# A Householder step rearranged on four engines: `v_col` early, grid pivots on GpSimd, the diagonal in batches, the column product before the row product

## The chip, the cores and the metric

The kernel runs on all 8 cores of one Trainium2 chip. Each core holds 16 of the 128 batch entries and does everything else (the eigenvectors too) on its own; the cores don't talk. The time is the device time of the slowest core, in microseconds. The engines are named as the profile names them: PE (TensorE matmul; PEld is its weight load), DVE (VectorE), ACT (ScalarE), POOL (GpSimd), SP (SyncE).

## What is computed

`x` has shape (128, 128, 128), `adj` is a 128 x 128 graph. Two pre-norm blocks with a residual follow each other:

```
deg = sum(A, 0) + sum(A, 1) - diag(A)
L_norm = d^-1/2 (diag(deg) - A) d^-1/2
U = eigenvectors of L_norm                      # 128 x 128
x = x + U · MLP(Uᵀ · relu(layernorm(x)))        # block 1
h = relu(layernorm(x)); two graph convolutions; four LSTMs over windows of 1 to 4
x = x + h                                       # block 2
```

The eigenvectors take more than half of the time, as they are one long chain on one 128 x 128 matrix. This case is about their first stage, the reduction of L_norm to tridiagonal form.

## The kernel before

The first stage is a loop of 126 Householder steps, k = 0 to 125. At step k the part of matrix A from column w = k + 1 on is still full; step k removes one row and column. Each engine has its own written-out instruction list, and semaphores tie them together. An instruction list is worked off in order, so what waits holds up everything behind it on its engine.

One step runs like this. PE copies the current column `x_col` into a row over all partitions (bank 0). ACT takes the root of its squared norm (`sigma`, line 599) and copies the row to SBUF twice (`x_row`, line 600, and `v_row`, line 604). DVE forms `inv_sigma` (line 1262), `beta`, `den`, the first entry of `v_row` (1269), the Householder vector `v_col` and `tau` (1272). As soon as A is written, PE computes the row product x·A (bank 1) and then the column product A·x (bank 2), and when `v_col` is there, the row v·A (bank 3). DVE reduces the row product against `v_row` to the scalar `m_col` (1276), forms `q_col`, and from it and ACT's `y_scaled` (609) the next step's `x_col`. PE can start the next row with that, while DVE still updates the matrix: `k_col`; B = (v·A) tx - A; `tu` from `pab` (ACT, 611); A = `x_row_tau` tu - B, where `x_row_tau` comes from ACT (615). Beside this, POOL makes `ab` (427), `neg_e2` (430) and `tx` (432), and then the diagonal entry of the tridiagonal matrix (438, 441), which waits for ACT's `p_beta` (613).

The matrix then has to be searched for eigenvalues. A Sturm recurrence on a grid of 16 shifts per partition runs along with the loop: row j of it is pivot_j = (d_j - shift) + neg_e2 / pivot_(j-1). Before the change POOL writes d_j - shift (`shifted_diagonal`, line 419), and DVE does the reciprocal (1194) and the multiply-add, spread over two calls of `grid_step` in a step, from step 5 on, five rows behind the loop. In step 3 POOL catches up the first five shifted diagonals at once. Rows not done in the loop are done behind it.

Between its real work PE multiplies ones into bank 7 (`keep_warm`, listed in columns) after the row, after the two products and after v·A. Small one-off jobs (weight scaling, layer-norm statistics, transposes, masks) are hung into certain steps by `setup_act`, `setup_tensor`, `setup_dve`, `radius_setup` and `mask_level`. DVE's `scalar_tensor_tensor` goes through one helper, so all of these stand at line 1091, as all matmuls stand at 770.

## Time and profile before

| what | us |
|---|---|
| median of 3 runs (578.76 to 580.59) | 580.21 |
| the profiled execution | 579.38 |
| its span on the slowest core (575.6 to 577.7) | 577.7 |
| DVE busy | 501.7 (87%) |
| PE busy | 465.0 (80%) |
| ACT busy | 307.4 (53%) |
| POOL busy | 257.1 (45%) |
| chain that ended last: DVE / PE / issue / POOL | 52% / 33% / 6% / 5% |

The page cuts the span into 40 slices of 14.4 us; a digit is the busy share in tenths, and PEclk the clock granted to PE. The loop of steps runs from 10 to 308 us, slices 1 to 22.

```profile
PE   8798999899999999999994867300009899999995
PEld 3565655566666555556662753200004756445563
DVE  5799999999999999999998999999998484776665
ACT  3677776677777666666662247300001235876653
POOL 4567777766777666777776303105503000000000
PEclk9889999999999999999997559655558999999998
```

In a row of the timeline the first number is the start in us from the beginning of the span, the second the duration. A bracket at the end tells how long the engine sat idle before that row and what released it. DVE and ACT overlap their own instructions a little, so a start is often earlier than the end of the row above.

### The profile page before, as it was taken

How to read it: one execution, taken by the hardware profiler on the slowest of the kernel's cores; microseconds unless marked ns; L12 is line 12 of the kernel's file. 1: busy time of each engine (PE TensorE's matmuls, PEld its weight loads, DVE VectorE, ACT ScalarE, POOL GpSimd, SP SyncE). 2: the span in 40 equal slices, each digit the busy share in tenths (PEclk: the TensorE clock that was granted, in tenths of full speed). 3: DMA queues.
4: the chain of work that ended last, by engine and by line, in shares of the span. 5: the costliest groups of instructions: out<-in, count | busy, mean ns of one | idle time of the engine just before them, and what ended most of it. 6: DMA issues, size and time to landing. Idle time of an engine off the chain costs nothing.

```text
span 577.7 us, 11806 instructions; the slowest of 8 cores (575.6 to 577.7 us)
## 1 busy us (share of the span) xinstructions
PE 465.0 (80%) x2678; PEld 288.3 (50%) x2678; DVE 501.7 (87%) x3130; ACT 307.4 (53%) x1255; POOL 257.1 (45%) x888
## 2 busy tenths in 40 slices
PE   8798999899999999999994867300009899999995
PEld 3565655566666555556662753200004756445563
DVE  5799999999999999999998999999998484776665
ACT  3677776677777666666662247300001235876653
POOL 4567777766777666777776303105503000000000
PEclk9889999999999999999997559655558999999998
DMA  6300000000000000000000000000000000000002
GB/s 163 82 1 2 2 2 3 1 2 2 1 2 2 2 1 2 2 2 2 3 2 1 1 2 1 0 1 1 1 1 1 0 2 1 0 2 0 2 0 74
DMA packets 6111, 5.30 MB, mean 9 GB/s; under 512 B 244, under 2 KB 5016, under 8 KB 6040
## 3 DMA queue, kind: packets, MB, share of 16 engines
q1 hardware_dynamic: 6040, 4.54, 2.9%
q8 instruction: 21, 0.34, 0.3%
q14 instruction: 50, 0.41, 0.3%
HBM read 3.49 MB, written 1.05 MB: 8 GB/s over the span
## 4 chain that ended last, share of the span: by engine, by line
DVE 52%; PE 33%; issue 6%; POOL 5%; ACT 1%; DVEq 1%; POOLq 0%; ACTq 0%
PE bank L770 33%; DVE work L1091 19%; DVE step_cols L1091 8%; DVE grid_pivots L1091 3%; DVE work L1365 3%; DVE work L1367 3%; DVE work L1272 2%; DVE grid_recip L1194 2%; DVE work L1423 1%; DVE work L1262 1%; POOL late_cols L432 1%; POOL late_cols L427 1%; DVE m_cols L1276 1%; DVE v_row L1269 1%; POOL work L441 1%
## 5 line engine op out<-in xcount | busy, mean ns | idle before, releaser
L770 PE MATMUL bank<-ones,warm_weights 128*128 128x512 f16 (+1 forms) x841 | 232.5, 363 | 65.4 <-DVE work L1091 64.4
L770 PEld LDWEIGHTS bank<-work 128*128 128x128 f32 x1050 | 151.7, 194 | 106.5 <-DVE work L1091 94.8
L770 PE MATMUL bank<-work 128*128 128x1 f32 (+46 forms) x1050 | 187.7, 279 | 15.0 <-DVE work L1091 10.4
L770 PEld LDWEIGHTS bank<-ones,warm_weights 128*128 128x128 f16 x841 | 97.6, 129 | 91.7 <-issue 70.0
L1091 DVE SCALAR_TENSOR_TENSOR work<-work 128x10 f32<-128x10 f32 (+6 forms) x421 | 95.3, 264 | 11.0 <-ACT work L748 10.5
L609 ACT ACTIVATE step_cols<-bank,ident_tiny,step_cols 128x1 f32<-128x1 f32 x126 | 44.3, 351 | 32.9 <-PE bank L770 30.5
L441 POOL TENSOR_SCALAR work<-work 128x1 f32<-128x1 f32 x126 | 50.3, 399 | 13.9
L419 POOL TENSOR_SCALAR grid_pivots<-grid,work 128x16 f32<-128x16 f32 x127 | 37.7, 297 | 24.3 <-POOL work L441 21.9
L606 ACT ACTIVATE step_cols<-below,work 128x1 f32<-128x1 f32 x126 | 37.1, 295 | 19.8 <-DVE work L1262 16.5
L770 PE MATMUL bank<-H,split_weights 128*128 128x256 f16 (+2 forms) x198 | 47.6, 396 | 0.0
L739 ACT ACTIVATE work<-bank,bias_cols,sign_tmp 128x256 f32<-128x256 f32 (+2 forms) x66 | 36.9, 628 | 14.3 <-PE bank L770 14.0
L427 POOL TENSOR_SCALAR late_cols<-work 128x1 f32<-128x1 f32 x126 | 37.5, 297 | 15.3 <-DVE work L1091 11.4
L615 ACT ACTIVATE normal_turned<-work 128x126 f32<-128x126 f32 (+62 forms) x126 | 44.0, 349 | 0.0
L432 POOL TENSOR_SCALAR late_cols<-work 128x1 f32<-128x1 f32 x126 | 37.1, 294 | 12.0
L599 ACT ACTIVATE step_cols<-bank 128x1 f32<-128x1 f32 x126 | 21.6, 171 | 37.9 <-PE bank L770 37.6
L1091 DVE SCALAR_TENSOR_TENSOR work<-bank,late_cols,work 128x126 f32<-128x126 f32 (+62 forms) x126 | 34.9, 277 | 5.3 <-POOL late_cols L432 3.4
L669 ACT ACTIVATE small<-small 128x1 f32<-128x1 f32 x1 | 0.2, 203 | 71.9 <-DVE small L1466 71.9
L1091 DVE SCALAR_TENSOR_TENSOR work<-normal_turned,step_cols,work 128x126 f32<-128x126 f32 (+62 forms) x126 | 34.8, 276 | 0.3
L611 ACT ACTIVATE step_cols<-bank,late_cols 128x1 f32<-128x1 f32 x126 | 31.9, 253 | 2.9 <-POOL late_cols L427 2.6
L613 ACT ACTIVATE step_cols<-bank,work 128x1 f32<-128x1 f32 x126 | 32.7, 260 | 0.6 <-DVE m_cols L1276 0.6
L1091 DVE SCALAR_TENSOR_TENSOR grid_pivots<-grid_recip,work,grid_pivots 128x16 f32<-128x16 f32 x127 | 31.6, 249 | 1.4 <-DVE grid_recip L1194 0.5
L770 PEld LDWEIGHTS bank<-H,split_weights 128*128 128x128 f16 x198 | 20.6, 105 | 23.0 <-issue 1.0
(345 smaller groups left out, 922.3 us busy)
## 6 DMA issues: line engine op xcount, KB each, us to landing
X<-in_x_dram SPq DMA_DIRECT2D x2, 512.0 KB, 8.6
out_dram<-X SPq DMA_DIRECT2D x4, 256.0 KB, 3.1
w<-in_L_gnn_W_dram SPq DMA_DIRECT2D x2, 64.0 KB
wg<-in_L_gnn_Wg_dram SPq DMA_DIRECT2D x2, 64.0 KB
adj_s<-in_adj_dram SPq DMA_DIRECT2D x1, 64.0 KB, 2.0
bias_rows<-in_L_gnn_b_dram SPq DMA_DIRECT2D x2, 0.5 KB
bias_rows<-in_L_gnn_bg_dram SPq DMA_DIRECT2D x2, 0.5 KB
bias_rows<-in_L_gnn_bih_dram SPq DMA_DIRECT2D x1, 8.0 KB
```

What stands on the lines that cost most here:

```text
L419: pool.tensor_scalar(grid_pivots[:, j * GRID:(j + 1) * GRID], grid[:, :], -1.0, d_row[:, j:j + 1], ALU.mult, ALU.add).then_inc(grid_shifte ...
L427: pool.tensor_scalar(ab, A[:, w:w + 1], beta, None, ALU.mult).then_inc(ab_ready, 1)
L432: pool.tensor_scalar(tx, V[:, k:k + 1], tau, None, ALU.mult).then_inc(tx_ready, 1)
L441: pool.tensor_scalar(d_row[:, k + 1:k + 2], quads[:, k:k + 1], inv_sigma, inv_sigma, ALU.mult, ALU.mult).then_inc(tri_element, 1)
L606: A_.activation(inv_below, below[:, w:w + 1], ACT.Copy, scale=inv_sigmas[:, k:k + 1]).then_inc(inv_below_ready, 1)
L609: A_.activation(y_scaled, bank[2][:, 0:1], ACT.Identity, bias=ident_tiny[:, w + 1:w + 2], scale=inv_below).then_inc(ysc_ready, 1)
L611: A_.activation(pab, bank[2][:, 0:1], ACT.Identity, bias=ab).then_inc(pab_ready, 1)
L613: A_.activation(p_beta, bank[1][:, w:w + 1], ACT.Copy, scale=betas[:, k:k + 1]).then_inc(p_beta_ready, 1)
L615: A_.activation(x_row_tau[:, w + 1:N], x_row[:, w + 1:N], ACT.Copy, scale=taus[:, k:k + 1]).then_inc(xrt_ready, 1)
L739: A_.activation(unit(gate_slot[a][gi], z), unit(bank[4 * a + gi], z), GATE_FUNC[gi], bias=bias_cols[:, c:c + 1], scale=1.0 if p == 1 else ...
L770: return T.matmul(dst, lhsT, rhs, start=kw.get("start", True), stop=kw.get("stop", True))
L1091: return D.scalar_tensor_tensor(dst, in0, scalar, in1, op0, op1)
```

## The change

- `v_col` is computed right after `beta`, ahead of `den`. The first entry of the row is corrected in `x_row` itself, so the copy `v_row` and its wait go; ACT makes `neg_e2` in its place.
- POOL forms a whole grid row (two dependent instructions) at the start of a step, and DVE only the reciprocal, once a step, between `tu` and the update of A. The rows run five behind the loop from step 5 on; rows 121 to 127 are done behind it.
- The diagonal entries are formed in batches of four, two steps' lists sharing the work.
- `tu` waits for `pab`, and the update of A for `x_row_tau`. ACT makes `p_beta` last.
- PE does the column product ahead of the row product, and waits in addition for `p_beta` of the step before, which reads the bank that is overwritten.
- Fewer columns of filler (`warm_plan`).

```diff
-GRID_FROM, GRID_LAG, COUNT_ROWS = 5, 2, 8
+GRID_LAG, COUNT_ROWS, DIAG_BATCH = 5, 8, 4
+GRID_ROWS = STEPS - GRID_LAG
...
-WARM_AFTER_ROW, WARM_AFTER_PROD, WARM_AFTER_AV = (512, 128), (512,), (512, 512)
-LATE_STEPS, WARM_AFTER_LATE_ROW = 40, (512, 512, 128)
+def warm_plan(k):
+    if k < 40:
+        return (512,), (), (512, 512)
+    if k < 60:
+        return (512, 128), (128,), (512, 512)
+    return (512, 512), (256,), (512, 512)
...
-            def shifted_diagonal(j):
-                gp.wait_ge(grid_ready, 1)
-                gp.wait_ge(tri_element, j + 1)
-                pool.tensor_scalar(grid_pivots[:, j * GRID:(j + 1) * GRID], grid[:, :], -1.0, d_row[:, j:j + 1],
-                                   ALU.mult, ALU.add).then_inc(grid_shifted, 1)
+            def diag_batch(part, first, count, batch):
+                quad = quads[:, first:first + count]
+                if part == 0:
+                    gp.wait_ge(p_beta_ready, first + count)
+                    pool.tensor_tensor(quad, m_row[:, first:first + count], p_betas[:, first:first + count], ALU.subtract).then_inc(quads_ready, 1)
+                    pool.tensor_tensor(inv_squares[:, 0:count], inv_sigmas[:, first:first + count],
+                                       inv_sigmas[:, first:first + count], ALU.mult).then_inc(quads_ready, 1)
+                else:
+                    gp.wait_ge(quads_ready, 2 * (batch + 1))
+                    pool.tensor_tensor(d_row[:, first + 1:first + 1 + count], quad, inv_squares[:, 0:count], ALU.mult).then_inc(diag_ready, 1)
+
+
+            def grid_row(j):
+                pivot = grid_pivots[:, j * GRID:(j + 1) * GRID]
+                if j == 0:
+                    gp.wait_ge(grid_ready, 1)
+                    gp.wait_ge(first_diag_copied, 1)
+                    pool.tensor_scalar(pivot, grid[:, :], -1.0, d_row[:, 0:1], ALU.mult, ALU.add).then_inc(grid_pivot, 1)
+                    return
+                gp.wait_ge(diag_ready, (j - 1) // DIAG_BATCH + 1)
+                gp.wait_ge(grid_recip_ready, j)
+                then_pool(pool.tensor_scalar(grid_next_part[:, :], grid_recip[:, :], neg_e2[:, j - 1:j], d_row[:, j:j + 1],
+                                             ALU.mult, ALU.add))
+                pool.tensor_tensor(pivot, grid_next_part[:, :], grid[:, :], ALU.subtract).then_inc(grid_pivot, 1)
+
+            def shift_rows(first, end):
+                pool.tensor_tensor(grid_pivots[:, first * GRID:end * GRID].rearrange("p (k s) -> p k s", s=GRID),
+                                   d_row[:, first:end].unsqueeze(2).to_broadcast([N, end - first, GRID]),
+                                   grid[:, :].unsqueeze(1).to_broadcast([N, end - first, GRID]), ALU.subtract).then_inc(tail_shifted, 1)
 
             for k in range(STEPS):
                 w, beta, tau = k + 1, betas[:, k:k + 1], taus[:, k:k + 1]
 
+                if k >= GRID_LAG:
+                    grid_row(k - GRID_LAG)
                 gp.wait_ge(beta_ready, k + 1)
                 gp.wait_ge(a_ready, k + 1)
                 pool.tensor_scalar(ab, A[:, w:w + 1], beta, None, ALU.mult).then_inc(ab_ready, 1)
-
-                gp.wait_ge(row_copied, k + 1)
-                pool.tensor_scalar(neg_e2[:, k:k + 1], x_rows[k % 2][:, N:N + 1], -1.0, -TINY, ALU.mult, ALU.add).then_inc(row_used, 1)
                 gp.wait_ge(tau_ready, k + 1)
                 pool.tensor_scalar(tx, V[:, k:k + 1], tau, None, ALU.mult).then_inc(tx_ready, 1)
-                if k == GRID_FROM - 2:
-                    for j in range(k + 1):
-                        shifted_diagonal(j)
-
-                gp.wait_ge(p_beta_ready, k + 1)
-                pool.tensor_tensor(quads[:, k:k + 1], m_cols[:, k % 2:k % 2 + 1], p_beta, ALU.subtract).then_inc(quad_ready, 1)
-                gp.wait_ge(quad_ready, k + 1)
-                inv_sigma = inv_sigmas[:, k:k + 1]
-                pool.tensor_scalar(d_row[:, k + 1:k + 2], quads[:, k:k + 1], inv_sigma, inv_sigma, ALU.mult, ALU.mult).then_inc(tri_element, 1)
-                if k >= GRID_FROM - 2:
-                    shifted_diagonal(k + 1)
+                batch, part = divmod(k - DIAG_BATCH, DIAG_BATCH)
+                if batch >= 0 and part < 2:
+                    diag_batch(part, batch * DIAG_BATCH, DIAG_BATCH, batch)
                 if 0 <= k - MASKS_AT < 4 * LEVELS:
                     mask_level(*divmod(k - MASKS_AT, 4))
+
+            gp.wait_ge(diag_ready, STEPS // DIAG_BATCH)
+            shift_rows(GRID_ROWS, STEPS - 1)
+            last_batch = STEPS // DIAG_BATCH
+            for part in range(2):
+                diag_batch(part, last_batch * DIAG_BATCH, STEPS % DIAG_BATCH, last_batch)
+            gp.wait_ge(diag_ready, last_batch + 1)
+            shift_rows(STEPS - 1, N - 1)
...
                 A_.copy(x_row[:, w:N + 1], bank[0][:, w:N + 1]).then_inc(row_copied, 1)
                 if k == STEPS:
                     break
-                if w + 1 < N:
-                    A_.copy(v_row[:, w + 1:N], bank[0][:, w + 1:N]).then_inc(v_row_copied, 1)
+                A_.activation(neg_e2[:, k:k + 1], bank[0][:, N:N + 1], ACT.Copy, scale=-1.0, bias=-TINY)
                 act.wait_ge(inv_sigma_ready, k + 1)
                 A_.activation(inv_below, below[:, w:w + 1], ACT.Copy, scale=inv_sigmas[:, k:k + 1]).then_inc(inv_below_ready, 1)
                 act.wait_ge(col_psum, k + 1)
@@ -609,10 +639,10 @@
                 A_.activation(y_scaled, bank[2][:, 0:1], ACT.Identity, bias=ident_tiny[:, w + 1:w + 2], scale=inv_below).then_inc(ysc_ready, 1)
                 act.wait_ge(ab_ready, k + 1)
                 A_.activation(pab, bank[2][:, 0:1], ACT.Identity, bias=ab).then_inc(pab_ready, 1)
-                act.wait_ge(m_ready, k + 1)
-                A_.activation(p_beta, bank[1][:, w:w + 1], ACT.Copy, scale=betas[:, k:k + 1]).then_inc(p_beta_ready, 1)
                 act.wait_ge(tau_ready, k + 1)
                 A_.activation(x_row_tau[:, w + 1:N], x_row[:, w + 1:N], ACT.Copy, scale=taus[:, k:k + 1]).then_inc(xrt_ready, 1)
+                act.wait_ge(m_ready, k + 1)
+                A_.activation(p_betas[:, k:k + 1], bank[1][:, w:w + 1], ACT.Copy, scale=betas[:, k:k + 1]).then_inc(p_beta_ready, 1)
                 setup_act(k)
...
+                warm_row, warm_prod, warm_av = warm_plan(k)
+                keep_warm(*warm_row)
+                if k > 0:
+                    pe.wait_ge(p_beta_ready, k)
                 pe.wait_ge(a_ready, k + 1)
+                if k < STEPS:
+                    mm(bank[2][:, 0:1], A, x_col).then_inc(col_psum, 1)
                 mm(bank[1][:, w:N], x_col.to_broadcast([N, N]), A[:, w:N]).then_inc(prod_psum, 1)
                 if k == STEPS:
                     break
-                mm(bank[2][:, 0:1], A, x_col).then_inc(col_psum, 1)
-                keep_warm(*WARM_AFTER_PROD)
+                keep_warm(*warm_prod)
                 pe.wait_ge(v_ready, k + 1)
                 mm(bank[3][:, w:N], V[:, k:k + 1].to_broadcast([N, N]), A[:, w:N]).then_inc(av_psum, 1)
-                keep_warm(*WARM_AFTER_AV)
+                keep_warm(*warm_av)
                 setup_tensor(k)
...
+            def grid_step(k):
+                j = k - GRID_LAG
+                if j < 0:
+                    return
+                dve.wait_ge(grid_pivot, j + 1)
+                D.reciprocal(grid_recip[:, :], grid_pivots[:, j * GRID:(j + 1) * GRID]).then_inc(grid_recip_ready, 1)
+                if j % COUNT_ROWS == 0 and j > 0:
+                    count_grid(j // COUNT_ROWS - 1)
+
+
+            def grid_tail(j):
+                pivot = grid_pivots[:, j * GRID:(j + 1) * GRID]
+                dve.wait_ge(grid_recip_ready, j)
+                stt(pivot, grid_recip[:, :], neg_e2[:, j - 1:j], pivot, ALU.mult, ALU.add).then_inc(grid_pivot, 1)
+                if j < N - 1:
+                    dve.wait_ge(grid_pivot, j + 1)
+                    D.reciprocal(grid_recip[:, :], pivot).then_inc(grid_recip_ready, 1)
...
-                tau, v_col, m_col = taus[:, k:k + 1], V[:, k:k + 1], m_cols[:, k % 2:k % 2 + 1]
+                tau, v_col, m_col = taus[:, k:k + 1], V[:, k:k + 1], m_row[:, k:k + 1]
                 dve.wait_ge(norm_ready, k + 1)
                 D.reciprocal(inv_sigma, sigma).then_inc(inv_sigma_ready, 1)
                 dve.wait_ge(row_copied, k + 1)
                 stt(beta.bitcast(I32), alpha.bitcast(I32), SIGN_BIT, sigma.bitcast(I32),
                     ALU.bitwise_and, ALU.bitwise_or).then_inc(beta_ready, 1)
                 dve.wait_ge(beta_ready, k + 1)
+                stt(v_col, ident[:, w:w + 1], beta, x_col, ALU.mult, ALU.add).then_inc(v_ready, 1)
                 den_done = ops(stt(den, alpha, beta, norm2, ALU.mult, ALU.add))
-                dve.wait_ge(v_row_copied, k + 1)
-                D.tensor_tensor(v_row[:, w:w + 1], alpha, beta, ALU.add).then_inc(v_row_ready, 1)
-                stt(v_col, ident[:, w:w + 1], beta, x_col, ALU.mult, ALU.add).then_inc(v_ready, 1)
+                D.tensor_tensor(alpha, alpha, beta, ALU.add).then_inc(v_row_ready, 1)
                 after(den_done)
                 D.reciprocal(tau, den).then_inc(tau_ready, 1)
                 radius_setup(k, 0)
                 dve.wait_ge(prod_psum, k + 1)
                 dve.wait_ge(v_row_ready, k + 1)
-                D.tensor_tensor_reduce(scratch[:, w:N], p_rowx[:, w:N], v_row[:, w:N], 1.0, 0.0,
+                D.tensor_tensor_reduce(scratch[:, w:N], p_rowx[:, w:N], x_row[:, w:N], 1.0, 0.0,
                                        ALU.mult, ALU.add, m_col).then_inc(m_ready, 1)
                 dve.wait_ge(tau_ready, k + 1)
                 dve.wait_ge(inv_below_ready, k + 1)
                 q_done = ops(stt(q_col, x_col, tau, inv_below, ALU.mult, ALU.mult))
-                grid_step(k, True)
                 dve.wait_ge(ysc_ready, k + 1)
                 after(q_done)
                 dve.wait_ge(m_ready, k + 1)
@@ -1286,12 +1311,13 @@
                 dve.wait_ge(av_psum, k + 1)
                 k_done = ops(stt(k_col, p_av[:, w:w + 1], beta, m_col, ALU.mult, ALU.add))
                 dve.wait_ge(tx_ready, k + 1)
-                ops(stt(B[:, w + 1:N], p_av[:, w + 1:N], tx, A[:, w + 1:N], ALU.mult, ALU.subtract))
+                b_done = ops(stt(B[:, w + 1:N], p_av[:, w + 1:N], tx, A[:, w + 1:N], ALU.mult, ALU.subtract))
                 after(k_done)
-                dve.wait_ge(xrt_ready, k + 1)
+                dve.wait_ge(pab_ready, k + 1)
                 tu_done = ops(stt(tu, tx, k_col, pab, ALU.mult, ALU.subtract))
                 grid_step(k)
                 after(tu_done)
+                dve.wait_ge(xrt_ready, k + 1)
                 stt(A[:, w + 1:N], x_row_tau[:, w + 1:N], tu, B[:, w + 1:N], ALU.mult, ALU.subtract).then_inc(a_ready, 1)
                 radius_setup(k, 1)
...
-            for _ in grid_next:
-                pass
-            dve.wait_ge(grid_pivot, N - 1)
+            for j in range(GRID_ROWS, N):
+                if j == GRID_ROWS:
+                    dve.wait_ge(tail_shifted, 1)
+                if j == STEPS - 1:
+                    dve.wait_ge(tail_shifted, 2)
+                grid_tail(j)
```

`quad_ready`, `row_used`, `tri_element`, `grid_shifted` and `v_row_copied` go; `quads_ready`, `diag_ready`, `first_diag_copied` and `tail_shifted` come in their place. `x_row` is one of two alternating rows.

## Rows read from the trace of the kernel before

**Rows 1.** Windows of the loop, line 1262 alone: stretch, its us, DVE busy (steps), PEclk, DMA share, GB/s

```profile
10.04:25.44 15.40, 0.79 (x5) 0.99 0.58 158
25.44:34.79 9.35, 0.48 (x3) 0.65 0.00 1
34.79:124.37 89.58, 5.46 (x36) 1.00 0.01 2
124.37:306.33 181.96, 12.47 (x81) 1.00 0.01 2
```

**Rows 2.** Timeline, DVE, step 78: start us, duration us, engine, line, operation, out<-in

```profile
202.51 0.15 DVE L1262 RECIPROCAL work<-step_cols 128x1 f32<-128x1 f32 x1
...
203.18 0.21 DVE L1276 CUSTOM_DVE_ANT_0 work<-bank,v_row 128x49 f32<-128x49 f32 x1
...
203.34 0.22 DVE L1091 SCALAR_TENSOR_TENSOR step_cols<-work,step_cols 128x1 f32<-128x1 f32 x1
...
203.67 0.22 DVE L1091 SCALAR_TENSOR_TENSOR work<-step_cols,m_cols 128x1 f32<-128x1 f32 x1
...
203.94 0.26 DVE L1091 SCALAR_TENSOR_TENSOR work<-bank,late_cols,work 128x48 f32<-128x48 f32 x1
204.27 0.23 DVE L1091 SCALAR_TENSOR_TENSOR step_cols<-late_cols,step_cols 128x1 f32<-128x1 f32 x1
...
204.60 0.26 DVE L1091 SCALAR_TENSOR_TENSOR work<-normal_turned,step_cols,work 128x48 f32<-128x48 f32 x1
204.78 0.15 DVE L1262 RECIPROCAL work<-step_cols 128x1 f32<-128x1 f32 x1
```

**Rows 3.** Timeline, ACT, the same step: `y_scaled`, `x_row_tau`, the next step's root

```profile
203.29 0.35 ACT L609 ACTIVATE step_cols<-bank,ident_tiny,step_cols 128x1 f32<-128x1 f32 x1 [0.30 <-PE bank L770]
...
203.83 0.34 ACT L615 ACTIVATE normal_turned<-work 128x48 f32<-128x48 f32 x1
204.40 0.17 ACT L599 ACTIVATE step_cols<-bank 128x1 f32<-128x1 f32 x1 [0.24 <-PE bank L770]
```

**Rows 4.** Timeline, PE's weight loads: two products of A, then the next row

```profile
202.64 0.52 PEld L770 LDWEIGHTS bank<-work 128*128 128x128 f32 x4 [0.29 <-DVE work L1091]
...
203.94 0.30 PEld L770 LDWEIGHTS bank<-work 128*128 128x128 f32 x2 [0.36 <-DVE work L1091]
```

**Rows 5.** Timeline in the LSTM, where a PE load waits for two semaphores

```profile
501.40 0.43 DVE L1618 TENSOR_SCALAR H<-work 128x512 f16<-128x512 f32 x1
...
501.94 0.13 PEld L770 LDWEIGHTS bank<-H,split_weights 128*128 128x128 f16 x2 [0.46 <-issue]
```

**Rows 6.** Timeline, DVE, step 9, with 117 columns left

```profile
37.83 0.28 DVE L1276 CUSTOM_DVE_ANT_0 work<-bank,v_row 128x118 f32<-128x118 f32 x1
...
38.03 0.22 DVE L1091 SCALAR_TENSOR_TENSOR step_cols<-work,step_cols 128x1 f32<-128x1 f32 x1
...
38.34 0.22 DVE L1091 SCALAR_TENSOR_TENSOR work<-step_cols,m_cols 128x1 f32<-128x1 f32 x1
...
38.60 0.33 DVE L1091 SCALAR_TENSOR_TENSOR work<-bank,late_cols,work 128x117 f32<-128x117 f32 x1
38.97 0.22 DVE L1091 SCALAR_TENSOR_TENSOR step_cols<-late_cols,step_cols 128x1 f32<-128x1 f32 x1
...
39.25 0.33 DVE L1091 SCALAR_TENSOR_TENSOR work<-normal_turned,step_cols,work 128x117 f32<-128x117 f32 x1
```

**Rows 7.** Timeline, DVE, step 4: B, with the idle time before it

```profile
24.61 0.34 DVE L1091 SCALAR_TENSOR_TENSOR work<-bank,late_cols,work 128x122 f32<-128x122 f32 x1 [2.37 <-POOL late_cols L432]
```

**Rows 8.** Source view of lines 441 and 419: duration ns min/median/max, first and last start

```profile
L441 POOL TENSOR_SCALAR work<-work x126: 334/394/516, 12.0 to 308.2; 128x1 f32<-128x1 f32 x126
...
L419 POOL TENSOR_SCALAR grid_pivots<-grid,work x127: 272/294/433, 21.6 to 308.8; 128x16 f32<-128x16 f32 x127
```

**Rows 9.** Timeline behind the loop: POOL and DVE at the same time

```profile
310.69 2.07 POOL L467 TENSOR_TENSOR level_masks<-level_masks,work 128x896 f32<-128x896 f32 x1
310.85 1.94 DVE L1091 SCALAR_TENSOR_TENSOR grid_pivots<-grid_recip,work,grid_pivots 128x16 f32<-128x16 f32 x1
```

More of the change, by code:

```diff
@@ L160, in build_program @@
         step_cols = sb("step_cols", [N, 12])
-        sigma, inv_below, y_scaled, den, p_beta, q_col, pab, k_col, tu = (step_cols[:, i:i + 1] for i in range(9))
+        sigma, inv_below, y_scaled, den, q_col, pab, k_col, tu = (step_cols[:, i:i + 1] for i in range(8))
         late_cols = sb("late_cols", [N, 3])
@@ L210, in build_program @@
         R, weighted, peak = sb("R", [N, N]), sb("weighted", [N, N]), sb("peak", [N, N])
[L211 removed]
+        m_row, p_betas = sb("m_row", [N, N]), sb("p_betas", [N, N])
+        inv_squares, grid_next_part = sb("inv_squares", [N, DIAG_BATCH]), sb("grid_next_part", [N, GRID])
         edge_pivots, edge_recip = sb("edge_pivots", [N, 2 * SHIFTS]), sb("edge_recip", [N, SHIFTS])
@@ L1176, in radius_setup @@
                     dve.wait_ge(first_diag, 1)
[L1177 to L1197 removed]
+                    D.tensor_copy(d_row[:, 0:1], bank[6][:, N:N + 1]).then_inc(first_diag_copied, 1)
+            def grid_step(k):
[13 more added lines that the diff above has]
+                    D.reciprocal(grid_recip[:, :], pivot).then_inc(grid_recip_ready, 1)
             def count_grid(i):
@@ L1206, in _ @@
             grid_counted = [0]
-            grid_next, grid_at = grid_ops(), [0]
-            def grid_step(k, catch_up=False):
-                if k >= GRID_FROM and grid_at[0] + (1 if catch_up else 0) <= k - GRID_LAG:
-                    grid_at[0] = next(grid_next)
             radius_done = [0]
```

28 lines of the change are left out of this document (4 added, 24 removed).

## The prediction

> **What bounds the kernel now.** I read the page's chain of waits first. DVE leads it and PE comes second, and the longest part of the span is the loop of 126 reduction steps, in which the slices of the page show DVE as full as it gets. Then I cut the loop into four stretches with the windows view restricted to the first DVE instruction of a step, line 1262, whose count is the number of steps [rows 1]: 5 steps in 15.40 us, 3 in 9.35, 36 in 89.58 (2.49 each), 81 in 181.96 (2.25 each). Third, the timeline of single engines inside one step: late, with 48 columns left [rows 2 to 4], and early, with 117 [rows 6].
>
> The late step shows who is last. From the reciprocal at 202.51 to the next at 204.78 is 2.27 us, and nearly all of it is DVE issuing one instruction after another. Two starts are late because of ACT. `x_col` at 203.67 [rows 2] starts when ACT's `y_scaled` ends (203.29 + 0.35 [rows 3]) and also stands behind a grid reciprocal. `tu` at 204.27 starts 0.33 after B; it waits for ACT's `x_row_tau` (203.83 + 0.34 = 204.17 [rows 3]), though `tu` doesn't read it. PE isn't last here. It starts the two products of a step at 202.64 [rows 4], row product first, and the DVE reduction that reads the row product (203.18) follows DVE's own order. `y_scaled` needs the column product and starts 0.65 after PE's first load.
>
> Outside the ordinary step one thing stands out. In step 4 DVE sits 2.37 us [rows 7]: POOL was told in step 3 to shift five diagonals, blocked on a grid made only in step 4, and did all five before `ab` and `tx`. PE ran dry, its granted clock fell, and steps 5 to 7 ran at a mean of 0.65 of the full 2.4 GHz [rows 1].
>
> **The change part by part.**
>
> *The stall of step 4.* POOL now forms one grid row a step from step 5 on, when the grid and the first diagonal are long there, and nothing is batched up in front of `tx`. The 2.37 us go. The rest of steps 0 to 4 is 13.03 us, 2.61 each; with the loop worked out below and the radius work partly hidden I take 2.55, so 15.40 becomes 12.75: gain 2.65. Steps 5 to 7 should cost what their neighbours do, 3 x 2.46 = 7.4 for 9.35: gain 1.95.
>
> *DVE's list.* Gone in each step: the 16-wide multiply-add of the grid (to POOL) and the grid reciprocal between `q_col` and `x_col`; the reciprocal now takes the multiply-add's place between `tu` and A. `x_col` can follow `q_col` after 0.26 (0.22 and a handover of 0.04) in place of 0.33: 0.07. `tu` waits for `pab`, which ACT makes before `x_row_tau`. A DVE instruction of A's width (0.26) lets the next start after 0.18 [rows 2], 0.08 before its end, so B to `tu` falls from 0.33 to 0.18: 0.15. `tu` to A stays at 0.33, with one 16-wide instruction between as before. Against that, `v_col` goes ahead of `den`, so `tau` waits for `den`'s result: about 0.06. By DVE's order alone the late step would be 2.27 - 0.07 - 0.15 + 0.06 = 2.11. The early step [rows 6] likewise: 0.31 to 0.26 and 0.37 to 0.25 (0.33 - 0.08), so -0.05 and -0.12.
>
> *PE's order, the part that speaks against the change.* After A is written PE now does the column product, then the row product. Two loads cost 0.30 and four cost 0.52 [rows 4], so a product adds 0.22. One product with 49 columns answers 0.46 after its first load (203.94 to 204.40, where ACT's root starts) [rows 3, 4]; the row product as second of two therefore answers after 0.46 + 0.22 = 0.68, where 0.65 is the measured figure when the second has one column. The width adds 0.03 for 49 columns, so 0.72 for 118, and up to 0.78 with the rounding of that small difference; I take 0.75. The winner is `y_scaled`, which gets slack it can't use; the loser is the reduction `m`, behind which `x_col`, `k_col`, B, `tu` and A are queued.
>
> *An added wait.* PE must see `p_beta` of the step before (long there) as well as A. Where PE waits for two semaphores the trace has it start 0.11 after the last of them (501.40 + 0.43 to 501.94 [rows 5]); on one it is 0.05 (203.67 + 0.22 to 203.94 [rows 2, 4]). I take 0.11. Bounds: 0.05, if the order in which the two waits are taken spares the late one, and 0.11.
>
> *The loop that results.* A written, PE products, `m`, `q_col`, `x_col`, B, `tu`, next A. Late: `m` to A was 203.18 to 204.60, 1.42; less 0.07 and 0.15 is 1.20; plus A's own 0.26, the wait 0.11 and PE 0.68: 2.25. Early: 1.42 (37.83 to 39.25 [rows 6]) - 0.05 - 0.12 = 1.25; plus 0.33 + 0.11 + 0.75 = 2.44. So this loop, which was hidden until now, is longer than DVE's order (2.11) and binds; DVE would idle some 0.14 in front of `m`. Steps 44 to 124 have 83 to 3 columns, 43 on average: 2.24 x 81 = 181.2 for 181.96, gain 0.8. Steps 8 to 43 average 101 columns: 2.39 by the loop if row statistics and set-up work hide in DVE's new idle time, 2.49 as now if none does; the middle, 2.44 x 36 = 87.8 for 89.58, gain 1.8.
>
> *POOL and ACT.* POOL loses `neg_e2` (to ACT, in the place of the `v_row` copy) and the two-scalar diagonal product (0.39 median, 0.33 to 0.52 [rows 8]) except in batches, and gains two dependent 16-wide instructions ahead of `ab` and `tx`. Their price isn't in the trace: the first is bounded by the two-scalar form (0.33 to 0.52; I take 0.39), the second by the 16-wide form (0.27 to 0.43; 0.29) [rows 8]. They close a second loop: grid reciprocal 0.25, 0.39, 0.29, `ab` and `tx` at 0.29 each, B to `tu` 0.18, on to the reciprocal 0.15, sum 1.84, plus five handovers of 0.04 to 0.11: 2.04 to 2.39, middle 2.2. That is just under the 2.25, so I cost it at nothing; its cover is 0.05 a step. The batches stand behind `tx`, where the next step's first POOL instruction waits for the reciprocal anyway.
>
> *Tail.* One more grid row falls behind the loop, a multiply-add with its handover: +0.35.
>
> *Fewer filler columns.* 1,536 a step for 2,176 up to step 39, 1,792 for 2,688 up to 59, then 2,304. At full clock they hide nothing and I cost them at nothing; see the third rival.
>
> Sum: -2.65 - 1.95 - 0.8 - 1.8 + 0.35 = -6.85, on a profiled 579.38: 572.5. The median of the runs, 580.21, is 0.8 above that execution, so 573.5.
>
> **Rivals.**
>
> *PE's answer isn't last.* If the row product comes back earlier than I add up, or the two waits cost nothing, DVE's order binds: 2.10 in place of 2.24 over 81 steps (11 us) and 2.38 in place of 2.44 over 36 (2 us): 561. For it: 0.14 is a thin margin. Against: every term of the loop is a measured one.
>
> *POOL's loop binds.* At 2.36, near its upper end, steps 44 to 124 cost 0.12 more each, 10 us: 583; from 2.33 on the kernel is slower than before. For it: POOL and DVE already hold each other up where both read two tensors: the grid's multiply-add, elsewhere about 0.25, took 1.94 beside POOL's 2.07 [rows 9]. POOL's new subtraction is such an instruction, every step. Against: it has 16 columns, not 896. The Trainium skill (SBUF — State Buffer, Who interferes with whom) says a DVE instruction with two SBUF inputs and a GpSimd instruction that reads SBUF take turns on one port, each holding it to its end. By that rule, with which rows 9 agree, each meeting costs up to one of the 0.29, and at one meeting a step this rival's 583 would be the result.
>
> *PE's clock falls.* Three steps at a mean clock of 0.65 cost 1.95 over their price. With fewer filler columns and the same waits PE is idle more. One such stretch is hidden in the error; from four on the kernel is slower than before; ten give 593. For it: the clock did fall at the one gap of rows 7. Against: PE had been idle over 2 us there, and it ran at 1.00 through all 117 steps after [rows 1]. The Trainium skill (TensorE: Matmul & The Clock Gate, Part 1: The HAM clock gate) calls the slow clock the default, which activity releases; by that rule taking filler away is the wrong direction.
>
> *The stall stays*, because POOL still meets an unready grid: 4.6 back, 578.
>
> **How the numbers follow.** Forecast 0.45, PE not last 0.20, POOL's loop 0.17, clock 0.12, stall or another small loss 0.06. The range 560 to 585 takes in the first three and the last, and leaves out most of the clock's. Faster by over 0.3% (about what a measurement of this kernel can tell from no change) is under 578.5: forecast, first rival and a little of the second, 0.67. Within it: part of the second and the last, 0.13. Slower: the rest, 0.20.
>
> **What would show it.** DVE idle in front of the reduction that reads the row product (line 1276 now) released by PE, 0.1 to 0.2 in nearly every step: right; none, and a step of 2.1: first rival. Idle in front of B or the grid reciprocal released by POOL: second. PEclk under 1.00 between step 5 and the end of the loop: third. The step-4 gap gone in any case. I would be wrong altogether if the time came from behind the loop, which I leave unchanged.

## The result, and the profile after

The changed kernel is slower: 585.61 us (median of 4 runs) against 579.98 for the kernel before on the same chip, a ratio of 1.0094 with a 95% interval of 1.0078 to 1.011 (the kernel before has one run more here than in the table ahead). The forecast was 573.5, range 560 to 585, with a chance of 0.67 for faster. In some executions of any of these kernels the cores of a whole die run at a lower clock and take 8 to 12 us longer, as in one of the four here (597.16, left out of the ratio; the other three took 584.8 to 586.1) and in most on the second chip below, where runs are read by the cores that this spared, called undisturbed. The profiled execution took 585.1 us. Its cores don't agree (the five left out took 578.1 to 580.5):

```profile
core 0: 583.4 us, clock 0.892
...
core 4: 582.9 us, clock 0.889
...
core 7: 577.5 us, clock 0.922
```

Before, all eight lay between 575.6 and 577.7. So there are two things to explain: why core 7, the best, gained nothing, and why cores 0 and 4 lost 5 to 6 us more. The windows view answers both. The same four stretches as in [rows 1], first of core 0, then of core 7, line 1289 (the first DVE instruction of a step; 1262 before) alone:

```profile
10.04:23.18 13.14, 0.79 (x5) 1.00 0.68 182
23.18:30.92 7.74, 0.46 (x3) 1.00 0.02 4
30.92:122.83 91.91, 5.51 (x36) 0.94 0.01 1
122.83:312.49 189.66, 13.15 (x81) 0.97 0.01 2
```

```profile
10.04:23.39 13.35, 0.79 (x5) 1.00 0.79 204
23.39:31.12 7.73, 0.46 (x3) 1.00 0.02 4
31.12:121.76 90.64, 5.49 (x36) 1.00 0.00 1
121.76:308.12 186.36, 13.16 (x81) 1.00 0.01 2
```

Column two is the length. On core 7, where the clock stays at 1.00, steps 0 to 7 gained 2.05 and 1.62 us against [rows 1], but steps 8 to 43 lost 1.06 and steps 44 to 124 lost 4.40. On core 0 the clock of PE fell besides (0.94 and 0.97), and the loop took 4.37 us more than on core 7; the rest of its 5.9 us lies behind the loop. All engines of core 0, from 96 to 116 us and in the last steps:

```profile
96.00:116.00 20.00, 18.34 (x86) 12.68 (x86) 17.48 (x120) 12.02 (x61) 10.52 (x41) 0.74 0.01 2
...
300.00:312.00 12.00, 12.00 (x53) 9.03 (x52) 8.09 (x63) 5.97 (x32) 5.19 (x19) 0.50 0.01 1
```

After the stretch and its length come busy us of PE, PEld, DVE, ACT and POOL, then PEclk: 0.74 and 0.50. In the second row PE ran at 1.2 in place of 2.4 GHz all through and was busy all of the 12 us, and it is what the steps wait for: in four of them DVE sits idle in front of `m` for PE, 1.9 us together. Before, no core's clock fell between step 8 and the end of the loop.

Now one late step. Timeline of DVE, core 7, step 79, 48 columns left, the step to hold against [rows 2]:

```profile
203.07 0.22 DVE L1125 SCALAR_TENSOR_TENSOR work<-step_cols,m_row 128x1 f32<-128x1 f32 x1
...
203.80 0.23 DVE L1125 SCALAR_TENSOR_TENSOR work<-normal_turned,step_cols,work 128x48 f32<-128x48 f32 x1
204.01 0.16 DVE L1289 RECIPROCAL work<-step_cols 128x1 f32<-128x1 f32 x1
204.10 0.16 DVE L1125 SCALAR_TENSOR_TENSOR work<-work,step_cols 128x1 int32<-128x1 int32 x1
204.29 0.22 DVE L1125 SCALAR_TENSOR_TENSOR work<-ident,work 128x1 f32<-128x1 f32 x1
204.43 0.21 DVE L1125 SCALAR_TENSOR_TENSOR step_cols<-work 128x1 f32<-128x1 f32 x1
204.56 0.18 DVE L1296 TENSOR_TENSOR work<-work 128x1 f32<-128x1 f32 x1
204.68 0.16 DVE L1298 RECIPROCAL work<-step_cols 128x1 f32<-128x1 f32 x1
204.88 0.21 DVE L1302 CUSTOM_DVE_ANT_0 work<-bank,work 128x48 f32<-128x48 f32 x1
...
205.03 0.22 DVE L1125 SCALAR_TENSOR_TENSOR step_cols<-work,step_cols 128x1 f32<-128x1 f32 x1
205.34 0.22 DVE L1125 SCALAR_TENSOR_TENSOR work<-step_cols,m_row 128x1 f32<-128x1 f32 x1
205.48 0.21 DVE L1125 SCALAR_TENSOR_TENSOR step_cols<-bank,work,m_row 128x1 f32<-128x1 f32 x1
205.61 0.26 DVE L1125 SCALAR_TENSOR_TENSOR work<-bank,late_cols,work 128x47 f32<-128x47 f32 x1
205.78 0.21 DVE L1125 SCALAR_TENSOR_TENSOR step_cols<-late_cols,step_cols 128x1 f32<-128x1 f32 x1
```

And the row that matters of what the kernel before has in the gap of [rows 2] ahead of `m` at 203.18, behind `beta` and `den` and ahead of `v_col` (202.96) and `tau` (203.09):

```profile
202.89 0.15 DVE L1269 TENSOR_TENSOR v_row<-work 128x1 f32<-128x1 f32 x1
```

The gains that were forecast behind `m` are there. `tu` follows B after 0.17 (205.61 to 205.78) in place of 0.33, and no grid reciprocal stands between `q_col` and `x_col`. But `m` starts 0.87 after the step's first reciprocal, where it was 0.67. The sum alpha + beta, which `m` needs as the first entry of the row, was third behind the reciprocal and ended at 203.04, 0.14 ahead of `m`. It is now fourth (line 1296), behind `v_col` and `den`, ends at 204.74, and `m` starts 0.14 behind it. Same handover, one instruction later: that instruction is 0.14 of the 0.20, and small delays of those around it are the rest.

PE's load for the step and ACT's root, same core:

```profile
204.14 0.52 PEld L800 LDWEIGHTS bank<-work 128*128 128x128 f32 x4 [0.44 <-issue]
```

```profile
203.81 0.17 ACT L630 ACTIVATE step_cols<-bank 128x1 f32<-128x1 f32 x1 [0.52 <-PE bank L800]
```

The load starts 0.11 after A ends (203.80 + 0.23), as forecast. `m` follows 0.74 behind the load, 0.06 later than the 0.68 that I gave PE's answer. The sign that the prediction asked for, DVE idle in front of `m` and released by PE, isn't there: on core 7 the profile puts no idle time at this line down to PE in any of the 126 steps. Two loops compete for a late step. One goes through A: A, PE's two products, `m`, `q_col`, `x_col`, B, `tu`, A; it was my forecast. The other goes through the root: `x_col` (203.07) to ACT's root 0.74, to the reciprocal 0.20, to `m` 0.87, to `q_col` 0.15, to `x_col` 0.31, together 2.27. I hadn't added up the second. Its mark is that the reciprocal starts 0.03 after ACT's root ends (203.81 + 0.17 to 204.01); before, that was 0.21 in the late step, as it stood behind A.

On POOL, line 445 (first instruction of a grid row) and line 447 (the second), core 7:

```profile
L445 POOL TENSOR_SCALAR grid_next_part<-grid_recip,work x120: 347/349/433, 25.9 to 308.2; 128x16 f32<-128x16 f32 x120
```

```profile
L447 POOL TENSOR_TENSOR grid_pivots<-grid_next_part,grid x120: 218/222/241, 26.3 to 308.6; 128x16 f32<-128x16 f32 x120
```

Ahead of the first POOL waits for DVE's grid reciprocal (line 1219), 118.0 us in 120 steps or nearly 1 us a step, and `tx` ends 0.37 before B starts.

### The profile page after: what moved, and what is told of

Read it like the earlier page. It is cut to its first block, busy times and chain, and to the rows that moved or that the text cites. A ratio compares the mean times of both kernels' runs of the same rounds, so it can differ in the third digit from the quotient of the medians.

```text
span 583.4 us, 11307 instructions; the slowest of 8 cores (577.5 to 583.4 us)
## 1 busy us (share of the span) xinstructions
PE 453.6 (78%) x2511; PEld 274.1 (47%) x2511; DVE 496.7 (85%) x3010; ACT 314.2 (54%) x1255; POOL 203.5 (35%) x722
## 4 chain that ended last, share of the span: by engine, by line
DVE 56%; PE 35%; issue 7%; ACT 1%; DVEq 1%; POOL 0%; ACTq 0%; POOLq 0%
PE bank L800 35%; DVE work L1125 20%; DVE step_cols L1125 11%; DVE work L1395 3%; DVE work L1397 3%; DVE grid_recip L1219 2%; DVE work L1302 2%; DVE m_row L1302 1%; DVE work L1453 1%; DVE work L1289 1%; DVE work L1296 1%; DVE work L1451 1%; DVEq L1309 1%; DVE work L1298 1%; DVE ln_stats L1579 1%
## 5 line engine op out<-in xcount | busy, mean ns | idle before, releaser
L800 PE MATMUL bank<-ones,warm_weights 128*128 128x512 f16 (+2 forms) x674 | 203.0, 380 | 69.4 <-DVE work L1125 67.7
L800 PE MATMUL bank<-work 128*128 128x1 f32 (+44 forms) x1050 | 181.2, 280 | 31.5 <-DVE work L1125 27.3
L800 PEld LDWEIGHTS bank<-ones,warm_weights 128*128 128x128 f16 x674 | 78.8, 132 | 85.3 <-issue 73.5
L445 POOL TENSOR_SCALAR grid_next_part<-grid_recip,work 128x16 f32<-128x16 f32 x120 | 43.0, 358 | 119.9 <-DVE grid_recip L1219 119.9
L630 ACT ACTIVATE step_cols<-bank 128x1 f32<-128x1 f32 x126 | 21.6, 171 | 58.6 <-PE bank L800 58.1
L643 ACT ACTIVATE normal_turned<-work 128x126 f32<-128x126 f32 (+62 forms) x126 | 42.6, 338 | 0.0
L461 POOL TENSOR_SCALAR late_cols<-work 128x1 f32<-128x1 f32 x126 | 36.5, 290 | 14.3 <-DVE work L1125 13.3
L1125 DVE SCALAR_TENSOR_TENSOR work<-step_cols,m_row 128x1 f32<-128x1 f32 x126 | 27.7, 220 | 11.6 <-DVE step_cols L1125 0.3
L463 POOL TENSOR_SCALAR late_cols<-work 128x1 f32<-128x1 f32 x126 | 35.3, 280 | 5.5 <-DVE work L1298 4.4
L1302 DVE CUSTOM_DVE_ANT_0 work<-bank,work 128x127 f32<-128x127 f32 (+62 forms) x126 | 28.3, 225 | 8.5 <-PE bank L800 2.7
L645 ACT ACTIVATE p_betas<-bank,work 128x1 f32<-128x1 f32 x126 | 31.8, 252 | 0.3 <-DVE m_row L1302 0.2
L1125 DVE SCALAR_TENSOR_TENSOR work<-ident,work 128x1 f32<-128x1 f32 x126 | 27.9, 221 | 4.5
```

The lines of the kernel that those rows point to most:

```text
L445: then_pool(pool.tensor_scalar(grid_next_part[:, :], grid_recip[:, :], neg_e2[:, j - 1:j], d_row[:, j:j + 1], ALU.mult, ALU.add))
L461: pool.tensor_scalar(ab, A[:, w:w + 1], beta, None, ALU.mult).then_inc(ab_ready, 1)
L463: pool.tensor_scalar(tx, V[:, k:k + 1], tau, None, ALU.mult).then_inc(tx_ready, 1)
L643: A_.activation(x_row_tau[:, w + 1:N], x_row[:, w + 1:N], ACT.Copy, scale=taus[:, k:k + 1]).then_inc(xrt_ready, 1)
L645: A_.activation(p_betas[:, k:k + 1], bank[1][:, w:w + 1], ACT.Copy, scale=betas[:, k:k + 1]).then_inc(p_beta_ready, 1)
L800: return T.matmul(dst, lhsT, rhs, start=kw.get("start", True), stop=kw.get("stop", True))
```

## The experiments

Four runs went together on one chip (before: 579.41), four on a second, three on a third (before: 579.47). On the second chip the kernel before took 587.43.

**1. The changed kernel with the filler of before**

```diff
-def warm_plan(k): ...
+def warm_plan(k):
+    return (512, 128) if k < 40 else (512, 512, 128), (512,), (512, 512)
```

> The changed kernel with the filler columns of the kernel before (2,176 a step up to step 39, then 2,688, for 1,536, 1,792 and 2,304). Clock theory: six of eight cores of the changed kernel show a PEclk of 0.5 for 3.4 to 10.2 us between 86 and 119 us, and two for 30.7 us from 300 on, which makes the slowest core 583.4 where the undisturbed one needs 577.5; with the old filler no fall between 40 and 305 us, spans of 577 to 578.5 on all cores, time 579 to 580.5. Rival, the loss is in the order of work alone: 585 stays. If the filler stood in the way of v.A, every step would grow by up to 0.1 (10 us): 590.

580.96 us, ratio 1.0032 (1.0022 to 1.0043); all cores between 577.5 and 578.3. Core 0, steps 8 to 43 and 44 to 124:

```profile
31.12:121.87 90.75, 1.00 0.01 2
121.87:308.27 186.40, 1.00 0.01 2
```

They equal those of core 7 above to 0.11, and so do the first two (13.36 and 7.72). So the step itself is unchanged by the thin filler, and what it cost came by the clock: 4.65 us between the medians, 3.6 by the two ratios to the kernel before on the same chip. Everything else in the change together is 0.3% slower than before.

**2. The kernel before with the new filler plan alone** (the same `warm_plan` as in the changed kernel, nothing else)

> The kernel before with only the filler columns of the changed one. Clock theory: PEclk falls to 0.5 on some cores between 86 and 119 us as there, each fall costs 0.3 us per us of it, and the slowest core is 2 to 5 us longer: 582 to 585. Rival (the falls need the changed order of work too): 579 to 580, or under, as filler sits in front of v.A.

On the second chip, ratio 1.0012 (0.9924 to 1.0099), which settles nothing. The best cores of the profiled execution took 578.9 and 579.4, above all of before (575.6 to 577.7). Four of its ten executions had no disturbed core and took 581.1 to 582.2; five of the kernel before took 578.5 to 579.8. From 96 to 116 us, core 4 (clock 0.896 on the whole) of it:

```profile
96.00:116.00 20.00, 18.09 (x83) 12.99 (x82) 18.57 (x129) 11.95 (x61) 13.86 (x53) 0.74 0.01 2
```

and core 0 of experiment 1:

```profile
96.00:116.00 20.00, 18.14 (x108) 11.21 (x108) 18.57 (x128) 12.96 (x65) 11.05 (x44) 1.00 0.01 2
```

The clock falls in the old order of work too, at the same time as in the changed kernel, and not in the new order with the old filler. Six of its eight cores show a fall to 0.50 here (PEclk 0.66 to 0.92 over the 20 us); all eight of the kernel before show 1.00. It is the filler. Its cost in the old order is about 2 us by the executions named, which are few.

**3. The row product first again** (on experiment 1)

```diff
-                if k < STEPS:
-                    mm(bank[2][:, 0:1], A, x_col).then_inc(col_psum, 1)
                 mm(bank[1][:, w:N], ...).then_inc(prod_psum, 1)
+                if k < STEPS:
+                    mm(bank[2][:, 0:1], A, x_col).then_inc(col_psum, 1)
```

> As old_filler, and the row product ahead of the column product again. The forecast's theory (PE's late answer sets the step): about 0.1 a step at 117 columns and 0.03 to 0.05 at 48 come back, 4 to 6 us. New theory (the sum alpha + beta, now behind v_col and den, reaches the reduction 0.88 us after the step's first reciprocal, where PE's answer is 0.05 to 0.07 earlier or at most level): under 0.03 a step, 0 to 2 us.

580.11 us, ratio 1.001 (1.0001 to 1.002): 0.85 less than experiment 1. The step stays at 2.45 early and 2.27 late, and `m` still starts 0.73 to 0.75 after the load, though PE's answer now comes at least 0.15 earlier (experiment 5). What I took for PE's answer in the changed kernel isn't PE's answer alone. Something else stands at the same place.

**4. alpha + beta early** (on experiment 1)

```diff
-                stt(v_col, ...).then_inc(v_ready, 1)
                 den_done = ops(stt(den, alpha, beta, norm2, ALU.mult, ALU.add))
                 D.tensor_tensor(alpha, alpha, beta, ALU.add).then_inc(v_row_ready, 1)
+                stt(v_col, ...).then_inc(v_ready, 1)
```

> As old_filler, column product first as in the changed kernel, but alpha + beta and den ahead of v_col, as in the kernel before. New theory: the reduction could start 0.14 to 0.18 earlier, but PE's column-first answer is only 0.05 to 0.07 behind that: late steps (48 columns) go from 2.27 to 2.22, early ones (117) stay at 2.46, so 3 to 5 us. The forecast's theory, with PE last in every step: nothing changes, 0 to 1 us.

572.37 us, ratio 0.9876 (0.986 to 0.9893): 8.6 less than experiment 1, for one instruction moved behind two others. Core 7, DVE and PE's load:

```profile
201.07 0.15 DVE L1291 TENSOR_TENSOR work<-work 128x1 f32<-128x1 f32 x1
...
201.46 0.21 DVE L1298 CUSTOM_DVE_ANT_0 work<-bank,work 128x48 f32<-128x48 f32 x1
```

```profile
200.78 0.52 PEld L796 LDWEIGHTS bank<-work 128*128 128x128 f32 x4 [0.22 <-issue]
```

The sum ends at 201.22, 0.24 before `m`: no longer last. `m` now starts 0.68 after the load, exactly PE's answer as forecast, and a late step takes 2.24. In steps 8 to 19 nothing is gained (2.46): there PE's answer, 0.74 after the load, stands as late as the sum did.

**5. Both, the sum early and the row product first**

> Both together. New theory: two gates of nearly the same height stand in front of the reduction, and only with both gone does the step fall: to 2.12 to 2.16 with 48 columns and 2.30 to 2.36 with 117, so 11 to 15 us under old_filler, about 566. Forecast's theory: what row_first alone gives, 4 to 6 us, as the sum doesn't matter. If POOL's chain sets the step (2.2): 5 to 7 us, with idle time of DVE in front of B or the grid reciprocal.

564.71 us, ratio 0.9744 (0.9729 to 0.9759). Core 0, the same two stretches:

```profile
30.18:116.26 86.08, 5.52 (x36) 1.00 0.01 2
116.26:291.95 175.69, 13.16 (x81) 1.00 0.01 2
```

One late step on core 7, the reciprocal of `den` and `m`, then the load:

```profile
201.76 0.15 DVE L1294 RECIPROCAL work<-step_cols 128x1 f32<-128x1 f32 x1
201.84 0.20 DVE L1298 CUSTOM_DVE_ANT_0 work<-bank,work 128x45 f32<-128x45 f32 x1
```

```profile
201.25 0.52 PEld L796 LDWEIGHTS bank<-work 128*128 128x128 f32 x4 [0.21 <-issue]
```

`m` starts 0.59 after the load and 0.07 to 0.08 behind the reciprocal of `den`: now DVE's own order sets `m`, 0.72 behind the step's first reciprocal. The loop through the root closes the step at 2.15 (0.72, then 0.15, 0.35, 0.73 and 0.20): the next reciprocal still starts 0.03 after ACT's root ends. Steps 8 to 19 fall from 2.46 to 2.30, which neither edit did alone. The two edits together, with the filler of before:

| | sum late | sum early |
|---|---|---|
| column product first | 580.96 | 572.37 |
| row product first | 580.11 | 564.71 |

The order of the products is worth 0.85 us while the sum is late and 7.7 once it is early. Neither column alone would tell that.

**6. The kernel before with the column product first**, nothing else. First on the second chip, then on the third:

> The kernel before with only the column product moved ahead of the row product. There alpha + beta is formed before v_col and reaches the reduction in time, so PE's answer should be last: 0.68 after its first load at 48 columns (0.74 at 117) where the reduction now starts after 0.54 to 0.58. Forecast's theory of the PE loop: +0.10 to 0.13 a step late, +0.15 early, 12 to 16 us, 592 to 596. Rival (PE's order is worth nothing anywhere, as row_first in the changed kernel gave 0.9 us): 579 to 581.

> The kernel before with the column product ahead of the row product and nothing else, once more, as the chip of the first run was disturbed (587.43 for the kernel before). From its undisturbed cores: steps 8 to 43 dearer by 0.08 in the widest (m waits for PE, 0.74 after the load against 0.55), steps 81 to 124 cheaper, as B to tu falls from 0.33 to 0.17; spans 2 us shorter: 578. Theory on record in the prediction, that the answer of PE becomes the last event everywhere: 592.

The first run: 585.87 beside 587.43, a ratio of 0.9993 (0.9918 to 1.0068) that tells nothing. The second: 577.77 us beside 579.47, ratio 0.9972 (0.9962 to 0.9982). So the order that I called "the part that speaks against the change" is worth 1.7 us where everything else stays. On core 0, B and `tu` with 46 columns left:

```profile
207.80 0.26 DVE L1092 SCALAR_TENSOR_TENSOR work<-bank,late_cols,work 128x46 f32<-128x46 f32 x1
207.97 0.21 DVE L1092 SCALAR_TENSOR_TENSOR step_cols<-late_cols,step_cols 128x1 f32<-128x1 f32 x1
```

`tu` comes 0.17 behind B in place of 0.33 [rows 2]: with the column product early, ACT's chain of `y_scaled`, `pab` and `x_row_tau` is done in time. `m` does start later after the load, 0.68 for 0.54, and 0.74 for 0.55 in the wide steps. But late that loss of 0.14 is outweighed by B to `tu` (-0.16) and `tu` to A (0.27 for 0.33, -0.06), and the step is 0.1 shorter; steps 81 to 124 took 94.4 us in place of 97.0. Early there is less to give back: steps 8 to 19 took 30.4 in place of 29.8. My expectation counted the loss and not what it buys, and had the wrong sign.

**7. The semaphore that comes last put on the load itself** (on experiment 4). PE's load carries one semaphore, the one whose wait is written first; the other is taken in an instruction of its own ahead of it, as the operands in the traces show.

```diff
-                if k > 0:
-                    pe.wait_ge(p_beta_ready, k)
                 pe.wait_ge(a_ready, k + 1)
+                if k > 0:
+                    pe.wait_ge(p_beta_ready, k)
```

> old_filler_sum_early (PE's answer is last there in the early and middle steps) with PE's two waits written the other way round: A first, so that the load itself waits for it, then p_beta. If the load starts 0.05 after A in place of the measured 0.116: 0.06 in each step that PE sets, some 80 of them, 4 to 5 us: 568. If the order of the waits is nothing: 572.

On the second chip, the ratio 0.9854 is unclear (0.9667 to 1.0042). The undisturbed cores took 563.9 to 566.0 where experiment 4 had 569.2 to 570.6: 5 us less. A and the load, core 0:

```profile
201.09 0.22 DVE L1121 SCALAR_TENSOR_TENSOR work<-normal_turned,step_cols,work 128x46 f32<-128x46 f32 x1
201.37 0.52 PEld L796 LDWEIGHTS bank<-work 128*128 128x128 f32 x4 [0.15 <-DVE work L1121]
```

From A's end to the load it is 0.053 in place of 0.116, in 110 of 124 steps (0.09 at most in the others).

**8. The same on experiment 5**

> The old filler, the row product first, den and alpha + beta ahead of v_col (564.71 us, spans 561.3 to 563.2), and PE takes the long-standing semaphore of p_beta on a wait of its own and A's on the load itself. With the column product first that was worth 0.06 a step and 5 us of span. Theory: here it is worth only as much as x_col waits for y_scaled. In the run at 564.71, in steps 60 to 70, x_col starts 0.348 after q_col and 0.095 after y_scaled ends, while 0.305 is its floor behind q_col: so 0.035 to 0.04 a step from about step 62 on, some 2.5 us, and nothing earlier: 562, steps 8 to 43 unchanged to 0.3 us. Rival: the load gates every step through the reduction, 0.06 x 120 = 7 us: 557.5. Second rival: DVE's own order binds everywhere by now: 564.5.

564.32 us, ratio 0.9741 (0.9725 to 0.9758), against 564.71 in another group of runs: nothing that can be told. The load comes 0.06 earlier here too (0.053), but `m` then starts 0.64 after it in place of 0.58: it follows the reciprocal of `den` by 0.07 as before. `x_col` stayed 0.35 behind `q_col`, so it wasn't waiting for `y_scaled` either, and my theory for this run fell. The time is that of its second rival, and `m` does follow DVE's own order; the whole step doesn't, as the loop through the root still closes it (0.03 from root to reciprocal). What `x_col` waits for in these steps stays open.

**9. Experiment 5 with `x_col`'s waits in another order** (`after(q_done)` ahead of the wait for `y_scaled`)

> old_filler_row_first_sum_early with the three waits of x_col in another order, so that the instruction itself waits for q_col and y_scaled and m are waited for ahead of it. q_col to x_col was 0.31, my forecast had 0.26. If the order makes the 0.05: 0.05 in up to 126 steps, 4 to 6 us: 559 to 561. If the 0.31 has another cause: 564.7.

The undisturbed cores took 561.3 to 561.9, experiment 5's 561.3 to 563.2, and two executions without a disturbed core 564.0 and 564.7 where experiment 5 had 564.7: nothing gained on the whole. But the order of the waits did what was asked of it. `q_col` and `x_col` in a middle step, then ACT's `y_scaled` and `x_col` in a late one, core 0:

```profile
97.43 0.21 DVE L1121 SCALAR_TENSOR_TENSOR step_cols<-work,step_cols 128x1 f32<-128x1 f32 x1
97.68 0.22 DVE L1121 SCALAR_TENSOR_TENSOR work<-step_cols,m_row 128x1 f32<-128x1 f32 x1
```

```profile
167.38 0.35 ACT L635 ACTIVATE step_cols<-bank,ident_tiny,step_cols 128x1 f32<-128x1 f32 x1 [0.30 <-PE bank L796]
```

```profile
167.82 0.22 DVE L1121 SCALAR_TENSOR_TENSOR work<-step_cols,m_row 128x1 f32<-128x1 f32 x1
```

In steps 20 to 43 `x_col` follows `q_col` after 0.25, where it was 0.31, and these steps take 57.2 us in place of 58.1. From step 44 on `x_col` starts 0.089 after `y_scaled` ends in 77 of 81 steps: `y_scaled` is last there, and it is now waited for separately. Those steps take 176.7 in place of 175.7. So the 0.05 above my 0.26 is the price of waiting separately for `q_col`, and this edit only hands it on to `y_scaled`.

**10. The changed kernel, thin filler kept, with the sum early**

> The changed kernel, thin filler kept, with den and alpha + beta ahead of v_col alone. Were the two causes independent, it would save what it saved with the old filler, 8.6 us: 585.6 - 8.6 = 577.0, with falls of the clock between 86 and 112 us and at 300 us as in the changed kernel. Rival: a shorter step has less idle time of PE, so the falls go too: 572 to 573, as with the old filler. Second rival: the falls multiply, above 579.

575.05 us, ratio 0.9925 (0.991 to 0.9939). The sum saves 10.6 us here and 8.6 with the old filler, so the thin filler costs 2.7 in place of 4.65 (by the ratios 2.8 and 3.6). The clock still falls near 100 us on four of the eight cores, but in the late steps on none; the next fall is at 305 us, behind the loop. So the two causes mostly add. The time lies between the 577.0 of two independent causes and the first rival's 572 to 573, as the falls near 100 us stay and those at 300 us go; the second rival is out.

## Why the prediction was wrong, step by step

**What bounds the kernel now**: right in its readings, incomplete in two. I listed what each start waits for after `m`, and passed over the stretch from reciprocal to `m` with "follows DVE's own order". The row that mattered, line 1269, stood there, ending 0.14 before `m`. And I read steps 5 to 7 on the slowest core alone: its 9.35 us are one core's, the other seven took 8.0 to 8.2.

**The stall of step 4**: right in its cause, 0.4 to 0.6 short in size. On seven cores steps 0 to 4 took 13.1 to 13.4 (forecast 12.75, 15.40 before), steps 5 to 7 took 7.7 (forecast 7.4). Core 5 took 15.4 and 8.3: there ACT waited 1.83 us in these first steps for a weight that a DMA brings. It was not the slowest core, so this isn't in the sum below.

**DVE's list**: the failing step. It says that `v_col` ahead of `den` makes `tau` wait about 0.06. The edit moved alpha + beta as well, from ahead of `v_col` to behind it, and `m` waits for that: reciprocal to `m` went from 0.67 to 0.87, 0.14 more than the 0.73 I had. `q_col` to `x_col` is 0.31 in place of 0.26, the price of a separate wait (experiment 9). Together that is 0.19 on the loop through the root, which the prediction never added up: by its own values it would be 0.73 + 0.16 + 0.26 + 0.73 and the 0.20 from root to reciprocal, 2.08, under the 2.25 that it forecast; it is 2.27 and binds. Experiments 3 and 4 show it for the late steps: the order of the products hardly matters until the sum is moved, and moving it gives 8.6 us. B to `tu` (0.18, measured 0.17) was right, and `tu` to A (0.33) is 0.29.

**PE's order and the added wait**: right in size, 0.68 and 0.11 late, 0.74 and 0.11 early where I had 0.75. The loop through A, forecast at 2.25, is what experiment 4 shows at 2.24. The lower bound of the wait, 0.05 "if the order in which the two waits are taken spares the late one", is experiment 7.

**Steps 44 to 124**: forecast 181.2 (2.24 x 81 is 181.4), measured 186.4 on the cores with a steady clock. The regular step there is 2.27 on average for my 2.24, which makes 2.7 of the 5.2: the loop through the root hardly shortens with fewer columns (2.27 at 48, 2.22 at 13). Another 1.4 is an instruction that I didn't price: in every eighth step DVE counts grid rows, now between `tu` and A. The last 1.0 are one-off jobs that I didn't add here (step 50 takes 2.70, step 120 2.57). Core 7, step 77:

```profile
201.43 0.23 DVE L1125 SCALAR_TENSOR_TENSOR grid_flags<-grid_pivots,grid_flags 128x128 f32<-128x128 f32 x1
201.57 0.26 DVE L1125 SCALAR_TENSOR_TENSOR work<-normal_turned,step_cols,work 128x49 f32<-128x49 f32 x1
```

`tu` to A takes 0.43 in place of 0.29, ten times.

**Steps 8 to 43**: forecast 87.8, measured 90.6. The regular wide step came out at 2.46 for a forecast 2.44. What failed is the middle value: I let half of the set-up work and row statistics hide in DVE's new idle time, but the mean step is 2.52 where before it was 2.49. On the whole that is as if none had hidden, and the idle time that they were to hide in isn't there.

**POOL and ACT**: costed at nothing, and rightly. The first new instruction takes 0.35, the second 0.22 (I had 0.39 and 0.29). The rule cited from the Trainium skill (SBUF — State Buffer, Who interferes with whom) would have each meeting prolong one of the two; the 120 subtractions took 0.218 to 0.241 us, and `den`, which DVE runs beside them in most late steps and which reads two columns of SBUF, 0.21 to 0.23, so the trace of the changed kernel doesn't show it.

**Tail**: +0.35 isn't seen; from the last step on the eight cores took 269.3 to 270.9, those of the kernel before 270.4 to 272.1.

**Fewer filler columns, "I cost them at nothing"**: wrong, 3.6 to 4.65 us. The third rival had the mechanism and a chance of 0.12. Its argument against it, that the clock had fallen only behind 2 us of idle time and ran at 1.00 through 117 steps, was drawn from a kernel with the filler in it; it says nothing of one without. The rule of the Trainium skill named there (TensorE: Matmul & The Clock Gate, Part 1: The HAM clock gate) calls the slow clock the default; the trace goes that way, 0.50 for 10.2 us from 102 us on core 0, ahead of which PE was never idle for over 0.45 us after step 8.

Sum for the slowest core, against a forecast span of 577.7 - 6.85 = 570.9: the four stretches 0.6 + 0.3 + 2.8 + 5.2 = 8.9, core 0 over core 7 5.9, behind the loop -2.3; together 12.5, and 583.4 was measured. Two errors of the same sign. The sum in front of `m` alone, 8.6 us, is more than the forecast gain of 6.85; the filler alone is not.

## What to carry to other kernels

Where several engines close loops over one step, list every loop from an instruction back to itself, and give each its sum; the one that I hadn't added up was the longest by 0.02 to 0.05 (2.27 against 2.22 to 2.25), and taking it down gave 8.6 us. Edit two loops of nearly the same length together before you call either worthless. When a diff reorders a list, write down for every moved instruction who waits for it, also for the one that merely stands in between. Change filler in an experiment of its own: its price shows on single cores only, and the slowest core is the time. The version to keep here is the new layout with alpha + beta ahead of `v_col`, the row product first and the old filler: 564.7 us, 2.6% under the kernel before.

## What was unexpected of the hardware

- With two semaphores to wait for, it matters which is taken last. PE's load starts 0.053 after A when A's semaphore is on the load itself, and 0.116 when A's was waited for separately, with one that is long there on the load (experiments 4 and 7). DVE shows the same: `x_col` starts 0.25 behind `q_col` or 0.31 (experiments 9 and 5), and 0.03 behind the end of ACT's `y_scaled` (the kernel before, late steps) or 0.089 (experiment 9). On PE that is 5 us over the loop if the load is on the path, and nothing if it isn't (experiment 8).
- `m` starts 0.14 behind the end of a one-element instruction of its own engine that it waits for separately, in both kernels.
- With the thin filler the granted clock of PE falls to 0.50 on single cores and not on others of the same program: from 102 us for 10.2 us and from 300 us for 30.7 us on cores 0 and 4, not in the loop on cores 5 and 7, which run the same steps with the same instructions.
